# An LSTM in correction passes: the first pass stores both parts of the turned input, the second pass loads them

### What does this kernel compute?

```python
# x: (2, 2048, 512); r = fside (2, 2048); c = cond_1024 (2, 512); all float32
def sinkhorn(M, r, c):
    K = exp(-M / 0.1);  K = K / maximum(K.sum((-2, -1), keepdims=True), 1e-12)
    u, v = r[..., None], zeros;  u_prev = 1
    for _ in range(31):                      # frozen once max|u - u_prev| <= 1e-9
        v = c / maximum(K^T u, 1e-12);  u, u_prev = r / maximum(K v, 1e-12), u
    return u * K * v^T
def lstm(x, h0, Wx, Wh, b):                  # Wx, Wh: (512, 2048)
    xz = einsum('ntd,dk->ntk', x, Wx) + b;  c = zeros
    for t in range(2048):
        i, f, o, g = split(xz[:, t] + h @ Wh, 4)
        c = sigmoid(f) * c + sigmoid(i) * tanh(g);  h = sigmoid(o) * tanh(c)
        hs[:, t] = h
    return hs
x1 = x + sinkhorn(x, r, c)
out = x1 + lstm(x1, c, Wx, Wh, b)
```

### What was edited?

The first pass now also forms `xt_lo`: VectorE does the subtraction at the head of each step, from the PSUM bank that still holds the turned x1; so x1 is turned into two banks in alternation (`p_a`, `p_v`). `xt_hi` and `xt_lo` lie in one tile, and SyncE stores both (512 KB a step) to a new DRAM tensor. The second pass no longer turns or splits: SyncE loads the two parts (256 KB each, in place of x1's 256 KB) into `x_step` and `e_step`, and ScalarE copies them into `xt_hi` and `xt_lo` with two copies, where it made one before. TensorE waits for these copies ahead of the projection.

```diff
     g2_dram = nc.dram_tensor("g2_scratch", [REDO, P, H], F32, kind="Internal").ap()
+    xt_dram = nc.dram_tensor("xt_scratch", [L, P, 2 * M], F32, kind="Internal").ap()
     x1_dram = nc.dram_tensor("x1_scratch", [L, P, M], F32, kind="Internal").ap()
...
             ht = sb("ht", [P, 2, HB, P], F32R, mem)
-            xt_hi = sb("xt_hi", [P, 2, KC, P], F32R, mem)
-            xt_lo = sb("xt_lo", [P, 2, KC, P], F32R, mem)
+            xt = sb("xt", [P, 2, 2, KC, P], F32R, mem)
+            xt_hi, xt_lo = xt[:, :, 0, :, :], xt[:, :, 1, :, :]
             g_hi = xt_hi
...
-            x_turn = p_a[:, :].rearrange("p (k j) -> p k j", k=KC)
+            x_turn = [bank[:, :].rearrange("p (k j) -> p k j", k=KC) for bank in (p_a, p_v)]
             h_turn = [bank[:, 0:2 * P].rearrange("p (k j) -> p k j", k=2) for bank in (p_b, p_s)]
...
             first.x1_out = [sem(f"x1_out{j}") for j in range(2)]
-            for ph, name in ((first, "first"), (second, "second")):
-                ph.x_turned = sem(f"{name}_x_turned")
-                ph.xt_hi_ready = sem(f"{name}_xt_hi_ready")
-            second.xt_lo_ready = sem("xt_lo_ready")
+            first.x_turned = sem("x_turned")
+            first.xt_hi_ready = sem("xt_hi_ready")
+            first.xt_lo_ready = sem("xt_lo_ready")
+            first.xt_out = [sem(f"xt_out{j}") for j in range(2)]
+            second.xt_in = [sem(f"xt_in{j}") for j in range(2)]
+            second.xt_ready = sem("xt_ready")
+            second.projected = sem("projected")
             for ph, name in ((third, "third"), (again, "again")):
...
+                    def keep_xt(s):
+                        sp.wait_ge(first.xt_lo_ready, s + 1)
+                        sp.dma_start(xt_dram[s], xt[:, s % 2, :, :, :].rearrange("p i k j -> p (i k j)").bitcast(F32)).then_inc(first.xt_out[s % 2], 16)
+
+                    def load_xt(s, j):
+                        for i, part in enumerate((x_step, e_step)):
+                            sp.dma_start(part[:, j, :], xt_dram[s][:, i * M:(i + 1) * M]).then_inc(second.xt_in[j], 16)
+
                     keep_x1(0)
...
                             next_e(s + 4)
+                        if s == 0:
+                            keep_xt(0)
+                        if s + 1 < L:
+                            keep_xt(s + 1)
+                        first_stores(s)
                         if s >= L - 2:
                             j = s % 2
+                            sp.wait_ge(first.xt_out[j], 8 * L)
                             sp.wait_ge(first.x1_out[j], 8 * L)
                             sp.wait_ge(first.x_turned, s + 1)
-                            load_x1(second, j, j)
-                        first_stores(s)
-                        if s >= L - 2:
+                            load_xt(j, j)
                             sp.wait_ge(first.g_out[j], 16)
...
                         if s + 2 < L:
-                            sp.wait_ge(second.x_turned, s + 1)
-                            load_x1(second, s + 2, j)
+                            sp.wait_ge(second.xt_ready, 2 * s + 2)
+                            load_xt(s + 2, j)
                         sp.wait_ge(second.g_summed, s + 1)
...
                     for j in range(2):
-                        sp.wait_ge(second.x_turned, L)
+                        sp.wait_ge(second.xt_ready, 2 * L)
                         load_x1(third, REDO + j, j)
...
                 def _(act):
-                    def take_xt(ph, s, j):
-                        act.wait_ge(ph.x_turned, s + 1)
-                        nc.scalar.copy(xt_hi[:, j, :, :], x_turn).then_inc(ph.xt_hi_ready, 1)
+                    def take_xt(s, i, j):
+                        act.wait_ge(first.x_turned, s + 1)
+                        if not (isinstance(s, int) and s < 2):
+                            act.wait_ge(first.xt_out[j], 16 * i)
+                        nc.scalar.copy(xt_hi[:, j, :, :], x_turn[j]).then_inc(first.xt_hi_ready, 1)
+
+                    def round_xt(s, i, j):
+                        act.wait_ge(second.xt_in[j], 32 * i + 32)
+                        if not (isinstance(s, int) and s < 2):
+                            act.wait_ge(second.projected, s - 1)
+                        for n, part in enumerate((x_step, e_step)):
+                            nc.scalar.copy(xt[:, j, n, :, :], part[:, j, :].rearrange("p (k j) -> p k j", k=KC)) \
+                                .then_inc(second.xt_ready, 1)
...
                         round_w(k)
-                    take_xt(first, 0, 0)
+                    take_xt(0, 0, 0)
                     round_w(KC)
-                    take_xt(first, 1, 1)
+                    take_xt(1, 0, 1)
                     round_w(KC + 2)
...
                         if xt:
-                            take_xt(first, s + 2, j)
+                            take_xt(s + 2, i + 1, j)
                         if not last:
...
                     first_step(L - 2, L // 2 - 1, 0, xt=False)
-                    take_xt(second, 0, 0)
+                    round_xt(0, 0, 0)
                     first_step(L - 1, L // 2 - 1, 1, xt=False, last=True)
-                    take_xt(second, 1, 1)
+                    round_xt(1, 0, 1)
...
                         if xt:
-                            take_xt(second, s + 2, j)
+                            round_xt(s + 2, i + 1, j)
                         squash(second, s, 1)
...
                     def split_x(s, j):
-                        dve.wait_ge(second.xt_hi_ready, s + 1)
-                        dve.tensor_tensor(xt_lo[:, j, :, :], x_turn, xt_hi[:, j, :, :].bitcast(F32),
-                                          ALU.subtract).then_inc(second.xt_lo_ready, 1)
+                        dve.wait_ge(first.xt_hi_ready, s + 1)
+                        dve.tensor_tensor(xt_lo[:, j, :, :], x_turn[j], xt_hi[:, j, :, :].bitcast(F32),
+                                          ALU.subtract).then_inc(first.xt_lo_ready, 1)
...
                             form_p(3, 1, 1)
+                            split_x(0, 0)
                             dve.wait_ge(bias_in, 64)
...
                     dve.wait_ge(cleared, 2)
+                    split_x(1, 1)
...
-                    def first_step(s, i, j, more=True):
+                    def first_step(s, i, j, more=True, xt=True):
+                        if xt:
+                            split_x(s + 1, 1 - j)
                         for b in range(HB):
...
                         first_step(s, s // 2, s % 2, more=False)
-                    split_x(0, 0)
-                    first_step(L - 1, L // 2 - 1, 1, more=False)
-
-                    def second_step(s, i, j, xt=True, last=False, before=cell):
+                    first_step(L - 1, L // 2 - 1, 1, more=False, xt=False)
+
+                    def second_step(s, i, j, last=False, before=cell):
                         for b in range(HB):
...
                         form_h(second, s, 1)
-                        if xt:
-                            split_x(s + 2, j)
                         if not last:
...
                     take_first(second, 1)
-                    split_x(1, 1)
                     second_step(0, 0, 0, before=c_start)
...
                     steps(dve, 2, L - 2, second_step)
-                    second_step(L - 2, L // 2 - 1, 0, xt=False)
-                    second_step(L - 1, L // 2 - 1, 1, xt=False, last=True)
+                    second_step(L - 2, L // 2 - 1, 0)
+                    second_step(L - 1, L // 2 - 1, 1, last=True)
...
-                    def turn_x(ph, s, j, ready, count):
-                        pe.wait_ge(ready, count)
+                    def turn_x(s, j):
+                        pe.wait_ge(x1_ready, s + 1)
+                        if not (isinstance(s, int) and s < 2):
+                            pe.wait_ge(first.xt_lo_ready, s - 1)
                         for k in range(KC):
-                            last = pe.transpose(x_turn[:, k, :], x_step[:, j, k * P:(k + 1) * P], ident[:])
-                        last.then_inc(ph.x_turned, 1)
+                            last = pe.transpose(x_turn[j][:, k, :], x_step[:, j, k * P:(k + 1) * P], ident[:])
+                        last.then_inc(first.x_turned, 1)
...
                             pe.matmul(z[:, b, :], xt_hi[:, j, k, :], columns(wx_lo, k, b), start=(k == 0), stop=False)
-                            pe.matmul(z[:, b, :], xt_lo[:, j, k, :], columns(wx_hi, k, b), start=False, stop=False)
+                            last = pe.matmul(z[:, b, :], xt_lo[:, j, k, :], columns(wx_hi, k, b), start=False, stop=False)
+                        if b == HB - 1:
+                            last.then_inc(second.projected, 1)
...
-                    turn_x(first, 0, 0, x1_ready, 1)
+                    turn_x(0, 0)
                     pe.wait_ge(first.xt_hi_ready, 1)
...
                         if k == 0:
-                            turn_x(first, 1, 1, x1_ready, 2)
```

(20 more changed lines are left out.)

### What does the profiler show before the change?

How to read it: one execution, slowest core, us unless ns; L and a number is a source line. 1 busy time by engine, 2 the same in 40 slices (tenths; PEclk the granted TensorE clock), 3 DMA queues, 4 the chain that set the end, 5 groups by cost and what they waited for, 6 DMA issues and landing times.

```text
span 1627.9 us, 33615 instructions
## 1 busy us (share of the span) xinstructions
PE 1480.1 (91%) x11973; PEld 1023.8 (63%) x11973; DVE 1029.7 (63%) x2530; ACT 613.3 (38%) x1689; POOL 250.3 (15%) x376
## 2 busy tenths in 40 slices
PE   3699999999499999989999999999999999888886
PEld 3544444444377676767888888887676776655554
DVE  7766666666466677665555555565676767655555
ACT  7710111101354454442323333233454545444443
POOL 0011111111112232230101010011111111111111
PEclk9899999999799999999999999999999999999999
DMA  5011111112877766656666666667889896556563
GB/s 220 21 42 50 52 52 51 40 52 75 313 269 253 266 243 258 251 194 245 244 241 235 242 243 251 239 240 257 290 300 296 290 300 213 193 205 221 212 207 128
DMA packets 93872, 325.23 MB, mean 200 GB/s; under 512 B 10510, under 2 KB 12566, under 8 KB 68240
## 3 DMA queue, kind: packets, MB, share of 16 engines
q1 hardware_dynamic: 93840, 324.85, 56.4%
HBM read 183.52 MB, written 140.51 MB: 199 GB/s over the span
## 4 chain that ended last, share of the span: by engine, by line
PE 54%; DVE 10%; DMA 5%; issue 3%; ACT 2%; SPq 1%; DVEq 0%; ACTq 0%
PE z L1423 24%; PE z L1413 7%; PE z L1414 7%; PE z L1419 7%; PE z L1408 4%; DMA e_step<-e_scratch 3%; DVE ht L1161 2%; PE p_b L1402 2%; DVE gates L1142 2%; DVE gates L1144 2%; PE p_s L1402 2%; DVE z_old L1126 1%; PE p_a L1396 1%; DVE z_old L1119 1%; DVE h L1154 1%
## 5 line engine op out<-in xcount | busy, mean ns | idle before, releaser
L1423 PE MATMUL z<-weights,ht 128*128 128x512 f32 x1904 | 504.4, 406 | 39.3 <-DVE ht L1161 31.3
L1423 PEld LDWEIGHTS z<-weights,ht 128*128 128x128 f32 x1904 | 340.9, 189 | 147.4 <-DVE ht L1161 59.2
L999 ACT ACTIVATE gates<-z_old 128x384 f32<-128x384 f32 x304 | 156.5, 515 | 315.0 <-DVE z_old L1126 257.8
L1126 DVE TENSOR_TENSOR z_old<-z,z_old 128x512 f32<-128x512 f32 x176 | 112.4, 684 | 174.9 <-PE z L1423 174.9
L1413 PE MATMUL z<-lows,xt_hi 128*128 128x512 f32 x512 | 209.4, 409 | 0.0
L1414 PE MATMUL z<-weights,xt_lo 128*128 128x512 f32 x512 | 201.4, 393 | 0.0
L534 PE MATMUL z<-k_part,u_parts 128*3 128x512 bf16 x2976 | 169.5, 379 | 2.0 <-ACT turned L333 2.0
L546 PE MATMUL z<-turned,v_parts 128*3 128x512 bf16 x2976 | 169.2, 379 | 0.0
L939 POOL TENSOR_TENSOR g_new<-g_old,ht 128x512 f32<-128x512 f32 x54 | 70.1, 1298 | 505.4 <-PE z L1423 505.4
L1004 ACT ACTIVATE gates<-cell 128x256 f32<-128x256 f32 x240 | 99.9, 416 | 121.4 <-DVE cell L1149 121.4
L1408 PE MATMUL z<-weights,xt_hi 128*128 128x512 f32 x496 | 119.3, 393 | 11.5 <-DVE z_old L1119 11.5
(11 more groups left out here) (144 smaller groups left out, 1840.0 us busy)
## 6 DMA issues: line engine op xcount, KB each, us to landing
z_old<-z_scratch SPq DMA_DIRECT2D x88, 1024.0 KB, 4.8
z_scratch<-z_old SPq DMA_DIRECT2D x64, 1024.0 KB, 4.6
z_scratch<-w_raw SPq DMA_DIRECT2D x24, 1024.0 KB, 11.0
g_old<-g_scratch SPq DMA_DIRECT2D x88, 256.0 KB, 3.1
x_step<-x_scratch SPq DMA_DIRECT2D x64, 256.0 KB, 4.9
g_scratch<-g_new SPq DMA_DIRECT2D x56, 256.0 KB, 2.0
turned<-in_x_dram SPq DMA_DIRECT2D x8, 1024.0 KB, 12.0
e_step<-in_x_dram SPq DMA_DIRECT2D x32, 256.0 KB, 2.8
```

Of the source, the lines that this page charges most:

```text
L999: nc.scalar.activation(gates[:, b, 0:3, :], opened[:, 0:3, :], ACT.Sigmoid)
L1126: dve.tensor_tensor(z_old[:, j, b, :, :], bank(b), z_old[:, j, b, :, :], ALU.add).then_inc(ph.pre_ready, 1)
L1423: last = pe.matmul(z[:, b, :], ht[:, j, k, :], columns(wh_hi, k, b), start=(starts and k == 0), stop=(k == HB - 1))
```

### How fast was the old version?

| what | value |
|---|---|
| time, median of 3 runs (lowest to highest) | 1630.71 us (1629.06 to 1631.19) |
| time and span of the profiled execution | 1629.71 us, 1627.9 us |
| busy share of the span: TensorE, VectorE, ScalarE, GpSimd | 91%, 63%, 38%, 15% |
| first pass, 460 to 730 us: share of the DMA engines, rate | 66.8%, 245 GB/s |
| second pass, 740 to 1115 us: share of the DMA engines, rate | 64.7%, 239 GB/s |
| first pass, 466 to 560 us: TensorE busy | 90.16 of 94.00 us |
| second pass, 840 to 1150 us (reaches into the third): TensorE busy | 306.86 of 310.00 us |

### What did the forecast say?

The prediction took TensorE to bound the second pass and summed 1630.7 - 11.5 (turns) - 3.4 (seam) + 2 (store) = 1617.8 us, stated as 1617, range 1607 to 1630 us, with chance 0.79 for faster.

### Did it help?

The edit hardly moved the run time (-0.42%).

The kernel after takes 1623.76 us, the median of six runs (1620.56 to 1628.56), against 1630.95 us before; the ratio is 0.9958 with a 95% interval of 0.9947 to 0.9969. That is 7.2 us less, where 13.7 were forecast. The profiled execution of after took 1628.56 us, the slowest of the six, so its trace shows somewhat more loss than the median holds.

What follows compares the result with a forecast made beforehand.

Steps and rivals of the forecast that it cites:

- The turns of x1 in the second pass: Second pass, on TensorE: all 32 turns go, at 0.36 us a step, saving 11.5 us, all on the path.
- The wait for x1 at the seam: Seam between the passes: TensorE's idle 3.36 us until x1's load landed goes with that turn, saving about 3.4 us.
- The subtraction of the low part fits into VectorE's wait for TensorE: First pass, ahead of the bias additions: 0.69 us a step should fit into VectorE's wait of 2.2 us a step.
- The store of 512 KB a step costs 2 us: First pass: storing loads a DMA queue two thirds busy; 2 us added to VectorE's 10.3 us of waiting for e_step.
- The second pass's own extra traffic stays off the path: Second pass: 256 KB more a step and a second ScalarE copy cost nothing, both running about a step ahead of projection.
- loads of e_step that land 2 us later: Slower case, every fourth step: e_step loads land 2 us later, losing 16 us; chance of slower 0.12.
- a ScalarE held in the second pass: Slower case, second pass: late part loads hold ScalarE, squashed cell 0.5 us late each step, losing 16 us; slower 0.12.

### Why was the prediction right in direction and wrong in size?

The forecast was 1617 us (1607 to 1630; its sum gave 1617.8); the kernel took 1623.76, 7.2 us less than before instead of 13.7. The gains came out larger than forecast, 19.5 us in the traces instead of 14.9, and the first pass ate more than half of them. With the store cut to one partition's 4 KB a step and every instruction of the engines in place, the kernel took 1612.43 us, so the traffic of the store costs 11.3 us (1623.76 - 1612.43; 12.4 us if each is set against the kernel before of its own set of runs, 1630.95 and 1632.06 us). That is the main reason why the change brought so little. That the time still lies in the range is luck: larger gains hid a part of a loss that was far larger than forecast.

- **The turns of x1 in the second pass, forecast at 11.5 us: mechanism right, size short.** The second pass is bound by TensorE, and its steps went from 11.89 to 11.41 us, 15.0 us over the pass. The term was taken as the 0.36 us from the first turn's start to the next matmul's start. The step shows 0.48 us: the matmul behind the turns also holds TensorE longer, 0.31 us before (904.78 to 905.09 us) against the usual 0.23; the remaining 0.04 us is spread over the matmuls behind it.
- **The wait for x1 at the seam, forecast at 3.4 us: mechanism right, size short.** The stretch from the last step's first bias addition to the second pass's first addition fell from 16.52 to 12.00 us, 4.5 us. The projection begins 3.5 us earlier, as the idle 3.36 us and the turn behind it went; the other 1.0 us is that the matmuls behind the idle time no longer run at the lower clock: the granted clock was 0.55 from 736.6 to 739.8 us before, and 1.00 from 752.3 to 755 us after.
- **The subtraction of the low part fits into VectorE's wait for TensorE: right in ordinary steps.** There, in the first pass, the interval is the same with it and without it (8.8 to 9.0 us), and with all of the new engine work but without the traffic the first pass is 297.18 us against 294.17. That leaves 3.0 us for that work.
- **The store of 512 KB a step costs 2 us: the step that failed.** The store alone, put into the kernel before, made it 12.9 us slower (1644.99 against 1632.06 us). The forecast took the queue at its mean load, two thirds, and looked only at e_step, the load that VectorE already waited for; in the six steps of the loop in which a 1 MB weight piece is loaded that wait grew by 4.1 us (10.3 to 14.4). It did not follow the next load behind it. The load of x (the raw input of a later step) that is due in the step after such a piece stands behind the stores of h and z, and now behind 0.5 MB more, which take 1.27 us of the queue. x had no time in reserve: before the change it landed 0.13 us ahead of GpSimd's addition that forms x1. Now that addition began 1.1 to 1.4 us later in these six steps (in one of them 2.34 instead of 0.93 us behind the first bias addition) and so ran beside VectorE's gate products together with the GpSimd instruction after it.
- **What the late addition does.** Two products at 1.5 us, where before one took 1.4 and the other 0.4, make the step about 1.1 us longer; in two of six steps TensorE's granted clock fell behind the longer idle time (0.68 to 0.69 in the last 5.5 us of the step), and these took about 1.4 us more again. Over six such steps that is 9.0 of the 16.2 us that the first pass lost in the profiled execution; the steps with a piece itself add 3.9, the start and the end of the pass most of the rest. Delaying the addition by a wait alone, in the kernel before and with no traffic added, lengthened the same six steps by 9.4 us. Moving one of the two GpSimd instructions out of the way, in the changed kernel, brought them back from 67.60 to 58.45 us and the kernel from 1623.76 to 1616.91 us. That this is nearly the time forecast for the change is chance: the gains are 4.6 us larger than forecast, and the first pass still loses 5.6 us.
- **The second pass's own extra traffic stays off the path: right.** 256 KB more a step and a second copy on ScalarE left its steps at 11.34 to 11.48 us.
- **What could have made the kernel slower, by the forecast: loads of e_step that land 2 us later, and a ScalarE held in the second pass.** The first came at a third of that size, about 0.7 us a time; the second did not come, the steps of the second pass show no delay.

On the queue, the Trainium skill, page "DMA: Bandwidth & Descriptors", section "Queues, rings and completion order", says that descriptors are consumed in ring order on each DMA engine, and that SyncE owns one ring on each. The trace agrees: the turned x1, h, z and x landed in the order of their issue, x last, issued at 535.27 and landed at 542.09 us.

On the overlap, the Trainium skill, page "SBUF — State Buffer", section "Who interferes with whom", says that a VectorE instruction with two SBUF inputs contends with a GpSimd instruction that reads SBUF, over a port pair that is an exclusive lock. The trace agrees: a gate product took 1.54 us instead of 0.41 beside an addition of 1.29 us that began 0.03 us earlier, and ended 0.28 us after it.

Open: 3.0 us of the first pass remain without the traffic, 2.0 of them in the steps with a piece, where VectorE waited 12.5 us for e_step instead of 10.3; no run separates why. The lower clock was seen, not isolated. Three traces (the changed kernel, the store alone, the addition delayed) have 18 late steps in which TensorE stood idle for 1.73 to 1.91 us, and in 8 of them the clock fell; the three others have 18 such steps with 0.63 to 0.85 us, and it fell in none. What picks the 8 is not shown.

### What carries over to other kernels?

A store that nobody waits for is still paid by the loads queued behind it; so follow the queue at its fullest moment (here one step in four, 92% busy before the change) and ask of every load behind it who consumes it and how much time is left (here none), not only of the one that stands out as waited for. The name that a trace gives to the end of a wait is not enough for this: x landed 0.13 us before an addition whose wait the trace put down to TensorE. A load's lateness can cost more than the wait: it moves its consumer in time, and the question is then what that engine runs beside. Work that comes at no fixed time on GpSimd is best ordered so that it does not fall on VectorE's instructions with two SBUF inputs on the critical path.

### What did the runs show of the hardware?

- In the rows shown a VectorE product of 0.41 us took 1.36 to 1.54 us when a GpSimd tensor instruction of 1.3 to 1.5 us started up to 0.25 us ahead of it, and two in a row cost twice; a GpSimd instruction that started behind such a product grew from 1.3 to 1.47 us as well. The bias additions, which read one input from PSUM, kept their 0.68 us beside the same GpSimd addition (534.03 to 535.33 us before the change).
- An idle time of 1.90 us on TensorE was followed by a stretch of 5.4 us at a mean granted clock of 0.68 in one step; one of 1.75 us in another step of the same form was not (1.00 from 507 to 511.7 us). So a delay of 1.1 us came out as 2.4 in two of six steps.
- Four turns of 128x128 between matmuls cost 0.48 us of TensorE's time in the second pass, more than the 0.36 us from their start to the next matmul's.
